# Routed experts in one transformer block: output rows scaled by their share and scattered to a row per token and choice, plain loads at the end, SyncE as loader of the experts' weights

### What is the reference?

```python
h = layernorm(x) * (1 + ca) + sa
x = x + ga * attention(h)
h = layernorm(x) * (1 + cb) + sb
aff = sigmoid(h @ wa)                                  # 16 experts
topk_p, topk_i = top_k(aff, 2)
topk_p = topk_p / sum(topk_p)                          # the shares
def expert(x, g, gb, w1, b1, w2, b2):
    return (gelu(x @ g + gb) * (x @ w1 + b1)) @ w2 + b2
routed = sum over the token's two experts of share * expert(h)
shared = sum over both shared experts of expert(h)
out = x + gb_mod * (h + shared + routed)
```

### What was edited?

The rows of `xs_d` grow by five columns: the row number of the token's first choice in `r_d`, its two experts, its two shares. VectorE copies them behind the normalised rows before these are scattered (`label`); for batch 0 it does so after the tables, once the second load of batch 0's rows is in. In the block loop VectorE works out from them, for each row, the share that belongs to this block's expert and the row's destination (`meta`), scales the output with it where it copied before, and GpSimd scatters the block into `r_d`, one row for each token and choice. GpSimd now loads the row blocks too, and SyncE the experts' weights. At the end SyncE loads `r_d` in order, 1 MB a transfer, GpSimd adds the two choices of a tile, and VectorE multiplies and adds. Some small tiles move to other buffers (left out here).

```diff
+EXT = 5
+RW = D + EXT
...
-        self.xs_d = d("xs_d", [NBLK * PB, D], F32)
-        self.y_d = d("y_d", [NBLK * PB, D], F32)
+        self.xs_d = d("xs_d", [NBLK * PB, RW], F32)
+        self.r_d = d("r_d", [TOP * B * S + NBLK * PB, D], F32)
...
+        self.chain.after(nc.gpsimd.memset(self.h_w[:, :, D + 1:D + 3], -1.0))
+        pool.wait_ge(self.named, 16 * TB)
+        for t in range(TB):
+            self.chain.after(nc.gpsimd.tensor_scalar(self.h_w[:, t, D:D + 1], self.h_w[:, t, D:D + 1], float(TOP * B * S + t * P),
+                                                     None, ALU.add))
...
+                    if r:
+                        pool.wait_ge(N.xs_zero, 16 * (r // TB))
+                        N.chain.after(nc.gpsimd.tensor_scalar(N.h_w[:, :, D:D + 1], N.h_w[:, :, D:D + 1], float(TB * P), None, ALU.add))
+                    pool.dma_start(K.xs_d[r * P:(r + n) * P].rearrange("(t p) n -> p t n", p=P), N.h_w[:, 0:n]).then_inc(N.xs_zero, 16)
...
-                for b in range(B):
-                    sp.wait_ge(xs_out[b], 16 * TB * TOP)
-                sp.wait_ge(tab_ok, 1)
-                load_x(0, 0)
-                load_x(1, 1)
-                sp.wait_ge(bs_ok, 1)
-                load_x(2, 2)
-                load_x(3, 3)
+                sp.wait_ge(xs_out[LAST], 16 * TB * TOP)
                 for b in range(B):
                     sp.dma_start(gb4[:, b], K.mod_d[b:b + 1, 5 * D:6 * D].broadcast_to([P, D])).then_inc(g4_in, 16)
                 sp.wait_ge(sh_o, LAST * TB)
                 for e in (1, 2):
                     weights(None, ring2[:, e], e, None, pre_in[e])
                 keep(2)
-
-                def store(k, v):
-                    sp.wait_ge(yo_ok, k + 1)
-                    sp.dma_start(K.y_d[bass.ds(k * PB, PB), :], yo[:, v]).then_inc(y_out[v], 16)
-
-                def step(j, u):
-                    k = j * XS + u
-                    if left(j, u, XS):
-                        sp.wait_ge(tr, k + 1)
-                        load_x(k + XS, u)
-                    if past(j, u, 1):
-                        store(k - 1, (u + 1) % 2)
-
-                blocks(sp, step)
+                for e in range(RS):
+                    sp.wait_ge(pre_in[e], 32)
+                    sp.sem_inc(landed, 1)
+                sp.wait_ge(tab_ok, 1)
+                sp.sem_inc(step_p, 1)
+
+                def expert(e, i, s):
+
+                    sp.wait_ge(oo, sp.value_load(lead[0:1, bass.ds(e - 2, 1)], min_val=1, max_val=NBLK))
+                    sp.sem_inc(step_p, 1)
+                    sp.dma_start(ring1[:, s].rearrange("p c s n -> p (c s n)").bitcast(F32),
+                                 K.w1s_d[bass.ds(e, 1)].rearrange("a p c s n -> (a p) (c s n)")).then_inc(rw_in[s], 16)
+                    sp.dma_start(ring2[:, s].rearrange("p f s n -> p (f s n)").bitcast(F32),
+                                 K.w2s_d[bass.ds(e, 1)].rearrange("a p f s n -> (a p) (f s n)")).then_inc(rw_in[s], 16)
+                    sp.wait_ge(rw_in[s], i * 32)
+                    sp.sem_inc(landed, 1)
+
+                with sp.Fori(1, E // RS) as i:
+                    for s in range(RS):
+                        expert(i * RS + s, i, s)
+                for e in range(E // RS * RS, E):
+                    expert(e, e // RS, e % RS)
 
                 def load_sum(b):
                     sp.dma_start(total[b][:, :, :], K.sum_d[b].rearrange("t p n -> p t n")).then_inc(s_in[b], 16)
 
-                store(NBLK - 1, (NBLK - 1) % 2)
                 sp.wait_ge(bt_out, 16 * LAST)
                 load_sum(0)
-                sp.wait_ge(tr, NBLK)
+                for v in range(2):
+                    sp.wait_ge(y_out[v], 16 * ((NBLK - v + 1) // 2))
+
+                def load_r(b):
+                    for k in range(TOP):
+                        o, n = (k * B + b) * S, (b % RS * TOP + k) * TB
+                        sp.dma_start(got[:, n:n + TB], K.r_d[o:o + S].rearrange("(t p) n -> p t n", p=P)).then_inc(r_in[b], 16)
+
+                load_r(0)
+                load_sum(1)
+                load_r(1)
                 load_sum(2)
-                for v in range(2):
-                    sp.wait_ge(y_out[v], 16 * ((NBLK - v + 1) // 2) + 16)
-                load_sum(1)
+                load_r(2)
+                sp.wait_ge(a_ok, TB)
+                load_r(LAST)
...
-                spread(LAST, N.h)
+                spread(LAST, N.h_w)
                 pool.wait_ge(hx_in[0], 48)
+                pool.wait_ge(ext_ok, 1)
                 spread(0, hx[:, 0])
-                for e in range(RS):
-                    pool.wait_ge(pre_in[e], 32)
-                    pool.sem_inc(landed, 1)
+                for b in range(B):
+                    pool.wait_ge(xs_out[b], 16 * TB * TOP)
                 pool.wait_ge(tab_ok, 1)
 
-                def expert(e, i, s):
-
-                    pool.wait_ge(oo, pool.value_load(lead[0:1, bass.ds(e - 2, 1)], min_val=1, max_val=NBLK))
-                    pool.sem_inc(step_p, 1)
-                    pool.dma_start(ring1[:, s].rearrange("p c s n -> p (c s n)").bitcast(F32),
-                                   K.w1s_d[bass.ds(e, 1)].rearrange("a p c s n -> (a p) (c s n)")).then_inc(rw_in[s], 16)
-                    pool.dma_start(ring2[:, s].rearrange("p f s n -> p (f s n)").bitcast(F32),
-                                   K.w2s_d[bass.ds(e, 1)].rearrange("a p f s n -> (a p) (f s n)")).then_inc(rw_in[s], 16)
-                    pool.wait_ge(rw_in[s], i * 32)
-                    pool.sem_inc(landed, 1)
-
-                with pool.Fori(1, E // RS) as i:
-                    for s in range(RS):
-                        expert(i * RS + s, i, s)
-                for e in range(E // RS * RS, E):
-                    expert(e, e // RS, e % RS)
-
-                for v in range(2):
-                    pool.wait_ge(y_out[v], 16 * ((NBLK - v + 1) // 2) + 16)
+                def load_x(k, u):
+                    pool.dma_start(xg[:, u], K.xs_d[bass.ds(k * PB, PB), :]).then_inc(x_in[u], 16)
+
+                def place(v, u):
+                    pool.indirect_dma_start(out=K.r_d, out_offset=bass.IndirectOffsetOnAxis(ap=dest[:, u:u + 1], axis=0),
+                                            in_=yo[:, v], in_offset=None).then_inc(y_out[v], 16)
+
+                load_x(0, 0)
+                load_x(1, 1)
+                pool.wait_ge(bs_ok, 1)
+                load_x(2, 2)
+                load_x(3, 3)
+
+                def step(j, u):
+                    k = j * XS + u
+                    if left(j, u, XS):
+                        pool.wait_ge(meta_ok, k + 1)
+                        pool.sem_inc(step_q, 1)
+                        load_x(k + XS, u)
+                    if past(j, u, 1):
+                        pool.wait_ge(yo_ok, k)
+                        pool.sem_inc(step_q, 1)
+                        place((u + 1) % 2, (u + 3) % XS)
+
+                blocks(pool, step)
+                pool.wait_ge(yo_ok, NBLK)
+                place((NBLK - 1) % 2, (NBLK - 1) % XS)
+
                 for t in range(NT):
-                    n = t % (RS * XS)
-                    if t >= RS * XS:
-                        pool.wait_ge(o_ok, t - RS * XS + 1)
-                    for k in range(TOP):
-                        pool.indirect_dma_start(out=got[:, n * TOP + k], out_offset=None, in_=K.y_d,
-                                                in_offset=bass.IndirectOffsetOnAxis(ap=pos[:, k, t:t + 1], axis=0)
-                                                ).then_inc(r_in[t], 16)
+                    b, i = t // TB, t % TB
+                    n = b % RS * TOP * TB + i
+                    if i == 0:
+                        pool.wait_ge(r_in[b], 32)
+                    if t >= NA:
+                        pool.wait_ge(o_out[t % NA], 16)
+                    nc.gpsimd.tensor_tensor(at[:, t % NA], got[:, n], got[:, n + TB], ALU.add).then_inc(a_ok, 1)
...
-                def scaled(t):
-                    act.wait_ge(r_in[t], 32)
-                    if t >= NA:
-                        act.wait_ge(o_out[t % NA], 16)
-                    nc.scalar.activation(at[:, t % NA], got[:, t % (RS * XS) * TOP], ACT.Copy, scale=wt[:, 0, t:t + 1]).then_inc(a_ok, 1)
-
...
+                    for b, dst in ((2, hx[:, 0]), (1, hx[:, 1]), (LAST, N.h_w)):
+                        label(b, dst)
                     dve.sem_inc(pos_ok, 1)
+
+                def label(b, dst):
+
+                    ch.after(v.tensor_copy(dst[:, :, D:D + EXT], ext[:, b * TB:(b + 1) * TB]))
 
                 def shares():
                     ch.after(tt_(mt[:, :], m1[:, :], m2[:, :], ALU.add))
                     ch.after(v.reciprocal(mt[:, :], mt[:, :]))
-                    ch.after(tt_(wt[:, 0], m1[:, :], mt[:, :], ALU.mult))
-                    ch.after(tt_(wt[:, 1], m2[:, :], mt[:, :], ALU.mult))
+                    ch.after(tt_(ext[:, :, 3], m1[:, :], mt[:, :], ALU.mult))
```

(134 more changed lines are left out.)

1 line of the change is left out of this document (removed).

### What did one profiled run look like?

How to read it: one execution, slowest core, us unless ns; L and a number is a source line. 1 busy time by engine, 2 the same in 40 slices (tenths; PEclk the granted TensorE clock), 3 DMA queues, 4 the chain that set the end, 5 groups by cost and what they waited for, 6 DMA issues and landing times. The chain is left out here.

```text
span 1558.4 us, 24838 instructions
## 1 busy us (share of the span) xinstructions
PE 1375.0 (88%) x7108; PEld 1153.8 (74%) x7108; DVE 939.6 (60%) x1993; ACT 560.6 (36%) x1279; POOL 396.2 (25%) x318
## 2 busy tenths in 40 slices
PE   6839886569999989999899998998799899998994
PEld 3427665468888878888788887887587688787873
DVE  2458663357667797667867678775445343343338
ACT  2323221235444444444444444443221232232222
POOL 0004556300001390003900039100646100000035
PEclk9968898789999999999999999999899999999997
DMA  9985778999988858658586665962728768888457
GB/s 315 405 265 166 224 225 251 334 354 341 362 303 280 302 190 308 220 185 314 191 309 207 208 221 184 324 208 103 278 92 303 273 252 312 324 310 314 144 185 254
DMA packets 179944, 402.99 MB, mean 259 GB/s; under 512 B 24556, under 2 KB 81840, under 8 KB 169636
## 3 DMA queue, kind: packets, MB, share of 16 engines
q1 hardware_dynamic: 160392, 295.94, 56.1%
q0 software_dynamic: 19488, 106.24, 18.2%
HBM read 250.56 MB, written 151.57 MB: 258 GB/s over the span
## 5 line engine op out<-in xcount | busy, mean ns | idle before, releaser
L995 ACT ACTIVATE a_pr<-a_pr,a_nmax 128x128 f32<-128x128 f32 (+3 forms) x256 | 142.3, 557 | 122.2 <-DVE a_nmax L1060 121.9
L1060 DVE CUSTOM_DVE_ANT_0 a_pr<-a_psS,a_mask 128x128 f32<-128x128 f32 (+3 forms) x256 | 115.7, 487 | 38.6 <-PE a_psS L1148 33.0
L102 PE MATMUL a_psX<-a_hT,a_wqk 128*128 (+1 forms) x256 | 101.4, 396 | 40.3 <-POOLq L948 28.1
L1160 PE MATMUL a_psY<-a_pT,a_cv 128*128 128x256 f32 (+2 forms) x768 | 134.9, 325 | 1.9 <-DVE a_pT L1082 1.9
L1160 PEld LDWEIGHTS a_psY<-a_pT,a_cv 128*128 128x128 f32 x768 | 125.6, 190 | 14.6 <-issue 2.1
L1068 DVE TENSOR_SCALAR a_pr<-a_pr,a_rinv 128x128 f32<-128x128 f32 (+3 forms) x256 | 114.9, 512 | 2.3
L1093 DVE TENSOR_TENSOR n_acc<-a_psZ,n_acc 128x512 f32<-128x512 f32 x128 | 88.3, 690 | 44.6 <-PE a_psZ L104 41.4
L102 PE MATMUL a_psZ<-a_mh,a_oT 128*128 128x512 f32 x256 | 101.5, 397 | 6.3 <-issue 5.0
L103 PE MATMUL a_psX<-a_hT,a_wqk 128*128 (+1 forms) x256 | 101.0, 395 | 0.0
L104 PE MATMUL a_psX<-a_hT,a_wqk 128*128 (+1 forms) x256 | 100.8, 394 | 0.0
L104 PE MATMUL a_psZ<-a_mh,a_oT 128*128 128x512 f32 x256 | 100.1, 391 | 0.0
(11 more groups left out here) (280 smaller groups left out, 3524.4 us busy)
## 6 DMA issues: line engine op xcount, KB each, us to landing
w1s_d<-a_ws SPq DMA_DIRECT2D x72, 512.0 KB, 2.9
a_wqk<-wqk_d SPq DMA_DIRECT2D x64, 512.0 KB, 4.7
a_mh<-mhl_d SPq DMA_DIRECT2D x32, 1024.0 KB, 6.6
s_ring<-w1s_d POOLq DMA_DIRECT2D x13, 2048.0 KB, 9.2
w2s_d<-a_ws SPq DMA_DIRECT2D x72, 256.0 KB, 3.4
qpe_d<-p_qs SPq DMA_DIRECT2D x64, 256.0 KB, 4.3
a_qpe<-qpe_d SPq DMA_DIRECT2D x64, 256.0 KB, 3.5
a_rw<-in_L_ffn_rw SPq DMA_DIRECT2D x128, 128.0 KB, 3.4
```

The lines of the kernel that those rows point to most:

```text
L102: nc.tensor.matmul(out, sh, mh, start=n == 0, stop=False)
L995: nc.scalar.activation(pr[i], pr[i], ACT.Exp, bias=nmax[:, i:i + 1], scale=-1.0, accum_out=rsum[:, i:i + 1]).then_inc(ex, 1)
L1060: nc.vector.tensor_tensor_reduce(out=pr[i], in0=score[i][:, 0:w], in1=mask[:, S - w:S], scale=-1.0, scalar=3e38, op0=ALU.add, op1=ALU.min, ...
L1160: m = nc.tensor.matmul(psY[:, q0:S], cv[:, j, cs], pT[:, ps, o:o + w], start=n == 0, stop=n == 11)
```

### What were the times without the change?

| | before |
|---|---|
| time, median of 3 runs | 1562.8 us (1560.91 to 1564.59) |
| profiled execution: its own time, its span | 1560.07 us, 1558.4 us |
| PE busy | 1375.0 us, 88% |
| DVE busy | 939.6 us, 60% |
| ACT busy | 560.6 us, 36% |
| POOL busy | 396.2 us, 25% |
| moved by DMA | 402.99 MB, mean 259 GB/s |

### Faster or slower?

Slower: a run takes 0.87% more time than it did.

| | before | after |
|---|---|---|
| time, median of 10 executions each | 1562.45 us | 1575.93 us |
| ratio after / before, 95% interval | | 1.0087 [1.0063, 1.0111] |
| profiled execution: its own time, its span | 1560.07 us, 1558.4 us | 1569.71 us, 1568.0 us |
| first shared matmul | at 1110.84 us | at 1104.92 us |
| to the second block's first transpose | 131.2 us | 147.9 us |

The kernel is slower by 0.87%, about 13.6 us. Executions after spread from 1569.8 to 1586.5 us, and the profiled one is at the low end. One of the ten executions before took 3702.53 us, the other nine 1560.9 to 1566.4 us; the ratio is taken from fast executions alone. The stages show where it went in that execution: +16.7 us ahead of the loop, -5.7 us in it, +4.5 us at the end, with a start of the shared experts 5.9 us earlier; together +9.6 us, the difference of the spans.

The account below looks back on a forecast made before the run. The prediction took TensorE to set the pace ahead of the block loop and VectorE to be nearly always busy at the end. Its sum was 1562.8 + 9.5 - 1 - 3.5 = 1567.8 us, given as 1568, range 1558 to 1577 us.

Parts of the forecast that it names:

- TensorE stands about 7.5 us: Ahead of the block loop: TensorE waits for batch 1's first update, held by VectorE's wait for the reload; +9.5 us with clock.
- Nothing behind the gap has room for it: Behind TensorE's stand ahead of the loop: no slack makes it good, so about +9.5 us stays.
- The clock has to rise again: Ahead of the loop, after TensorE's stand: an estimated 2 us for the rising clock and the small label copies.
- The loop: -1 us: Block loop: label instructions fit VectorE's idle time; SyncE as weight loader may give some back, scatters and x loads take it.
- The end: VectorE loses 11.4 us: End of the kernel: VectorE loses 16 operations, 11.4 us; later loads and GpSimd's sums leave 3.5 us of gain, -3.5 us.
- VectorE was nearly always busy at the end: End of the kernel: VectorE had hardly any idle time, so losing 16 operations, 11.4 us, would count.
- some 4 us later than the plain store: End of the kernel: the last scatter lands this much later than the store did, reducing the gain.
- The other side: Reload lands nearly 7 us earlier and the end keeps 8 us: about 1556 us; faster by over 0.2% had chance 0.18.

### Why was the prediction right in its main cause, wrong in two sizes and in the sign of the end?

**The main cause of the measured outcome is VectorE's wait for the second load of batch 0's rows (the reload), put ahead of the updates of batch 1, on which TensorE depends.** These two waits alone, put into the kernel before, cost 10.8 us (1574.38 against 1563.54 us, ratio 1.0080 [1.0054, 1.0105]). With the wait and the label (the five columns of batch 0's rows) moved behind those updates, the changed kernel fell from 1.0087 to 1.0023 of the time before, which leaves 3.6 us of 13.6. The wait costs so much because the reload lands late: with the same wait in place, but 2 MB of weights held back until the rows were in, the kernel took 1.0018 [0.9994, 1.0041] of the time before.

- *TensorE stands about 7.5 us, and 2 us more for the clock, ahead of the loop: +9.5 us.* The mechanism held: with the waits alone the gap was 7.6 us and the stage 10.1 us longer. In the changed kernel the term was too small: the gap was 14.3 us and the stage 16.7 us longer. The prediction took the reload's issue from the trace before. But SyncE issues it only when batch 2's eight scatters have landed. The eighth was issued 2.0 us later against TensorE, and the load of 2 MB of weights, which before went out behind it, now went out 0.5 us ahead of it. So it was 9.1 us from the eighth scatter's issue to the reload's, instead of 3.5 us. With the reload sent ahead of those 2 MB these were 3.2 us, and TensorE's gap was 2.5 us.
- *Nothing behind the gap has room for it.* That held: with the waits alone, the loop and the end were no shorter than before (259.9 and 58.7 us, against 258.0 and 58.4 us).
- *The clock has to rise again.* It held: at a granted clock of 0.50, the lower level of 1.2 GHz, the first tile behind the gap took 5.5 us instead of 2.7 us.
- *The loop: -1 us, since the scatters may take what the new loader gives.* Too small. The loop of the changed kernel was 5.7 us shorter in the profiled execution, and 2.3 to 3.7 us shorter in four kernels with the same loop. Swapping the loaders alone (SyncE for the experts' weights, GpSimd for the row blocks and the outputs) made the kernel before 0.43% faster [0.21%, 0.65%], about 7 us, though in its trace the loop was only 1.5 us shorter. The small operations on the labels cost the loop nothing that was seen.
- *The end: VectorE loses 11.4 us, of which 3.5 us are kept.* This step failed, in its sign: the end was 4.5 us longer (62.9 against 58.4 us). It counted GpSimd's sums as a delay between load and output and not as a load on VectorE. While GpSimd summed, VectorE's multiplies and adds took 1.7 us each instead of 0.65 us; the 16 multiplies together took 19.0 us instead of 10.3 us. With the sums on VectorE the end took 55.4 us, and the kernel was 6 us faster though VectorE had 16 operations more. The Trainium skill bears on this on its page "SBUF — State Buffer", section "Who interferes with whom": a VectorE instruction with two SBUF inputs contends with a GpSimd instruction that reads SBUF, and the second to issue is blocked until the first ends. The traces agree on which operations are slowed: the multiplies and adds with both inputs in SBUF went from 0.65 to 1.7 us, the one with an input in PSUM stayed at 0.68 us.
- *Two readings under that step.* That VectorE was nearly always busy at the end holds for the last 28 us (24.1 us busy); in the 29 us ahead of them it was busy for 17.0 us. And the last scatter did not land some 4 us later than the plain store: reading of the results began 3.8 us behind the start of VectorE's last output in the changed kernel, and 3.2 us behind it before.
- *The other side: the end keeps 8 us and the reload lands earlier.* Neither happened. With both faults repaired (label later, sums on VectorE) the kernel took 0.9976 [0.9955, 0.9996] of the time before. That is no better than the 0.9957 [0.9935, 0.9979] of the swapped loaders alone, so no run shows that scaling the rows in the loop and scattering them by token gains anything by itself.

The predicted time of 1568 us was 8 us under the measured 1575.9 us. In the one profiled execution the stage ahead of the loop was 7 us longer and the end 8 us longer than forecast, and the loop gave back some 5 us more; an earlier start of the shared experts, by 5.9 us, hides part of that. That the forecast came as near as it did is in part luck, since the loop made good part of what the other two stages were off.

Left open: in which stage the swapped loaders gain their 7 us, what the stage ahead of the loop still loses once the gap is gone or short (3.3 to 5.4 us in three kernels), and why the executions of the changed kernel spread over 17 us. Part of the spread can lie in the gap, which was 14.3 us in one execution and 17.6 us in another with the same code in that stage.

### What carries over to other kernels?

Before a wait goes into an engine's queue, look at what stands behind it in program order: the wait ahead of a label of 0.18 us cost over 10 us, because four updates that TensorE needed stood behind it. If a transfer is issued on completion of others, its time of issue has to be worked out anew, with what else is on the DMA engines by then; here a scatter 2.0 us later and a load of 2 MB 0.5 us earlier changed places, and the wait grew from 3.5 to 9.1 us. And work moved to GpSimd is not free for VectorE while both read SBUF: with 16 sums moved back to VectorE the end was 7.5 us shorter.

### What did the runs show of the hardware?

- VectorE and GpSimd, both summing or multiplying tiles of 128x512 float32 in SBUF, slow each other: VectorE's operation took 1.7 us instead of 0.65 us, GpSimd's sum 1.6 us (6.39 us for 4), where in the kernel before four GpSimd operations of this size took 5.05 us (1.3 us each) at 524.93 us, while VectorE worked on tiles in PSUM. With one input in PSUM, VectorE was not slowed (0.68 us).
- A scatter of 128 rows of 2 KB landed 3.1 us after its issue where a load of 2 MB was held back, 3.3 to 3.5 us in three kernels where that load was issued 1.9 us behind it, and 9.0 to 10.3 us in four kernels where it was issued 0.4 to 0.5 us ahead of it. A reload of 1 MB took 7.3 us without that load and 13.0 to 15.3 us with it.
